# Second LayerNorm's inverse deviation moved into the node factor behind the weight product, adjacency products in f16 halves, residual kept in SBUF

## What was changed

The inverse deviation rsd is positive and the same for all features of a node, so relu(v * rsd) = relu(v) * rsd, and it can stand behind the weight product. The change computes it for nodes on partitions (variance by one column per node tile) and multiplies it into the node factor dvl of layer 0. XH and XL hold the centred values. YH and YL are f16 and carry a power-of-two scale (yscale), made from a norm of the weights and a bound of the inputs (weight_norm on TensorE, feature_scale on VectorE); Z is scaled back by yback. The counts stay f16 in C16 and the identity is added there, so XT keeps its place and the store and reload of it are gone. The loops over layers are unrolled, banks of features and adjacency outputs are exchanged.

```diff
-        CF = at("CF", Z1, [NT, NP], F32R)
+        LNS = at("LNS", Z1 + 5024, [NP], F32)
-        YH = at("YH", Z4, [NT, D], F32R)
-        YL = at("YL", Z4 + 5120, [NT, D], F32R)
+        YH = at("YH", Z4, [NT, D], F16)
+        YL = at("YL", Z4 + 2560, [NT, D], F16)
...
# SyncE
-                sp.dma_start(C16[:, 0:NT - 1, :], c16_dram[:, 0:NT - 1, :]).then_inc(c16_in, 16)
-                sp.dma_start(C9[:, :], c16_dram[:, NT - 1, :]).then_inc(c16_in, 16)
-                sp.wait_ge(kan_copied, NG + 1)
-                sp.dma_start(x1_dram..., XT[:, :, 0:N]).then_inc(x1_out, 16)
-        sp.dma_start(XR[:, :, 0:N], x1_dram...).then_inc(xr_in, 16)
+                sp.dma_start(C16[:, :, :], c16_dram).then_inc(c16_in, 16)
...
# GpSimd
-                d = CF[:, t, t * P:(t + 1) * P]
-                nc.gpsimd.tensor_tensor(d, d.bitcast(F32), ident[:, :], ALU.add)
+                d = C16[:, t, t * P:(t + 1) * P]
+                nc.gpsimd.tensor_tensor(d, d, ident16[:, :], ALU.add)
...
# ScalarE
+            def gw_squared(l, out):
+                nc.scalar.activation(out, GWf, ACT.Square, accum_out=gsx[:, l, 0:1])
             def high_part(g):
-                act.wait_ge(ln_y, g + 1)
+                act.wait_ge(ln_dev, g + 1)
+            def deviations(i):
+                nc.scalar.activation(rsd[:, t], bank[:, VAR_BANKS[i], ...], ACT.Sqrt, bias=tiny[:, 1:2], scale=1.0 / D)
-                nc.scalar.mul(YH[:, t, :], bank[:, t % YB, :], dvc[:, t:t + 1])
+                nc.scalar.mul(YH[:, t, :], bank[:, YB + t % YB, :], dvl[:, l, t:t + 1])
-            def widen(t):
-                nc.scalar.copy(CF[:, t, :], src).then_inc(cf_copied, 1)
...
# VectorE
-            def inverse(g):
-                V.reciprocal(rst[:, g % 2, :], rst[:, g % 2, :])
-            def normalized(g):
-                for c in range(DC):
-                    ins = V.tensor_tensor(y, y, rst[:, g % 2, :], ALU.mult)
+            def inverse(i):
+                V.reciprocal(rsd[:, t], rsd[:, t])
+                dve.drain()
+                V.tensor_tensor(dvl[:, 0, t], dvl[:, 0, t], rsd[:, t], ALU.mult).then_inc(ln_inv, 1)
+            def feature_scale(l):                 # ten small steps on one or two columns
+                dve.wait_ge(gw_sums, l + 1)
+                ...
+                V.reciprocal(yback[:, l:l + 1], yscale[:, l:l + 1])
+                V.tensor_scalar(dvl[:, l, :], dvc[:, :], yscale[:, l:l + 1], None, ALU.mult).then_inc(gw_scale, 1)
             added(0)
             added(1)
             centered(0)
             centered(1)
+            feature_scale(0)
             squares_added(0)
             squares_added(1)
-            inverse(0)
-            normalized(0)
-            inverse(1)
-            copied(NG - 1)
-            split_low(0)
-            added(2)
-            normalized(1)
-            centered(2)
-            split_low(1)
-            squares_added(2)
-            inverse(2)
-            feature_low(0, 0), feature_low(0, 1)
-            normalized(2)
-            split_low(2)
+            dve.wait_ge(k_used, (NG - 1) * UNITS + RING + XL_FREE)
+            split_low(0)
+            split_low(1)
+            inverse(0)
+            copied(NG - 1)
+            added(NG - 1)
+            feature_low(0, 0)
+            centered(NG - 1)
+            feature_low(0, 1)
+            squares_added(NG - 1)
+            feature_low(0, 2)
+            split_low(NG - 1)
...
-                        V.tensor_tensor(Z[...], bank[:, YB + u % YB, 0:G], dvb[...], ALU.mult)
+                        V.scalar_tensor_tensor(Z[...], bank[:, u % YB, 0:G], yback[:, l:l + 1], dvb[...],
+                                               ALU.mult, ALU.mult)
# TensorE
+            def variances(i):
+                for t in range(t0, t1):
+                    ins = mm(bank[:, VAR_BANKS[i], t - t0:t - t0 + 1], LNS[:, t * P:(t + 1) * P], ones[:, 0:1],
+                             start=True, stop=True)
+            def weight_norm(l):
+                mm(bank[:, SUM_BANK[l], 0:2], ones[:, :], gsx[:, l, :], start=True, stop=True).then_inc(gw_sums, 1)
...
                     unit(g, u, turn_unit(n))
+                    if g == 2 and t == TURNS - 3:
+                        pe.wait_ge(kan_copied, NG)
+                        weight_norm(0)
+                        means(0)
+                        means(1)
...
-            means(2)
-            pe.wait_ge(xpads_zero, 2)
-            pe.wait_ge(kan_copied, NG + 1)
...
+                    for t in range(NT):
+                        pe.wait_ge(x_low, min(NG, -(-(t + 1) * P // G)))
+                        pe.wait_ge(y_low, t + 1)
+                        for c in range(DC):
+                            feature(t, c)
+                        if t == 1:
+                            pe.wait_ge(kan_copied, NG + 1)
+                            means(NG - 1)
+                        if t == LN_TILES[0][1] - 1:
+                            variances(1)
...
-                                ins = mm(bank[:, YB + u % YB, 0:G], Y[...], CF[:, j, g * G:(g + 1) * G], ...)
+                                ins = mm(bank[:, u % YB, 0:G], Y[...], C16[:, j, g * G:(g + 1) * G], ...)
+                        if u == 1 and l + 1 < LAYERS:
+                            weight_norm(l + 1)
```

More of the change, by code:

```diff
@@ L79 @@
 LATE_TURN = (1, 2, 2, 3, 3, 4, 5, 6)
+XH_FREE = 9
+XL_FREE = 14
+LN_TILES = ((0, 6), (6, 10))
+MEAN_BANKS = (4, 5, 0)
+VAR_BANKS = (6, 1)
+SUM_BANK = (7, 4, 4)
 def build(nc, x, xT, src_flat, dst_flat, WT, a_c, wk, gwT, gvec, outT):
     c16_dram = nc.dram_tensor("c16_scratch", (P, NT, NP), F16, kind="Internal").ap()
-    x1_dram = nc.dram_tensor("x1_scratch", (D, N), F32, kind="Internal").ap()
     with ExitStack() as ctx:
@@ L201, in build, with later_small @@
         assert base + 4 * z5[0] <= 229344, z5[0]
+        y5 = [used["iota"][0]]
+        def later_small(name, shape, dt=F32):
+            h = at(name, y5[0], shape, dt)
+            y5[0] = -(-used[name][1] // 8) * 8
+            return h
+        gsx = later_small("gsx", [LAYERS, 2])
+        gxw = later_small("gxw", [LAYERS - 1, 2])
+        gxj = later_small("gxj", [LAYERS - 1, 2, DC])
+        yscale = later_small("yscale", [LAYERS])
+        yback = later_small("yback", [LAYERS])
+        ywork = later_small("ywork", [2])
+        ywi = later_small("ywi", [2], I32)
+        dvl = later_small("dvl", [LAYERS, NT])
+        rsd = later_small("rsd", [NT])
+        assert y5[0] <= used["later"][1], y5[0]
         dT = at("dT", dvb_at, [2, P + 1], I32)
@@ L327, in build @@
         ln_var = sem("ln_var")
-        ln_y = sem("ln_y")
         x_high = sem("x_high")
         x_low = sem("x_low")
-        cf_copied = sem("cf_copied")
         cf_set = sem("cf_set")
         xpads_zero = sem("xpads_zero")
+        gx_set = sem("gx_set")
+        gw_squares = sem("gw_squares")
+        gw_sums = sem("gw_sums")
+        gw_scale = sem("gw_scale")
         gw_high = sem("gw_high")
@@ L737, in _ @@
             turn_high(NG * TURNS - 1)
[L739 to L744, removed]
+            def gw_squared(l, out):
+                act.wait_ge(gw_in, 16 * (l + 1))
+                nc.scalar.activation(out[:, :], GWf[:, :, :].rearrange("p c o -> p (c o)"), ACT.Square,
+                                     accum_out=gsx[:, l, 0:1]).then_inc(gw_squares, 1)
@@ L746, in high_part, with width @@
+            def width(g):
+                return min((g + 1) * G, N) - g * G
             def high_part(g):
-                act.wait_ge(ln_y, g + 1)
-                nc.scalar.activation(XH[:, :, g * G:(g + 1) * G], AGG[:, :, g * G:(g + 1) * G], ACT.Relu
-                                     ).then_inc(x_high, 1)
+                act.wait_ge(ln_dev, g + 1)
+                y = slice(g * G, g * G + width(g))
+                nc.scalar.activation(XH[:, :, y], AGG[:, :, y], ACT.Relu).then_inc(x_high, 1)
@@ L751, in squared @@
             def squared(g):
                 act.wait_ge(ln_dev, g + 1)
-                if g >= 2:
-                    act.wait_ge(ln_sqadded, g - 1)
-                nc.scalar.activation(sq2[:, 1 - g % 2, :, :], AGG[:, :, g * G:(g + 1) * G], ACT.Square).then_inc(ln_sqr, 1)
+                nc.scalar.activation(sqs[g][:, :, :], AGG[:, :, g * G:(g + 1) * G], ACT.Square).then_inc(ln_sqr, 1)
+            def deviations(i):
+                t = slice(*LN_TILES[i])
+                act.wait_ge(ln_var, i + 1)
+                nc.scalar.activation(rsd[:, t], bank[:, VAR_BANKS[i], 0:t.stop - t.start], ACT.Sqrt, bias=tiny[:, 1:2],
+                                     scale=1.0 / D).then_inc(ln_std, 1)
@@ L757, in _, with feature_high @@
+            def feature_high(l, t):
+                act.wait_ge(y_done, l * NT + (t + 1))
+                if l == 0:
+                    act.wait_ge(ln_inv, 1 if t < LN_TILES[0][1] else 2)
+                else:
+                    act.wait_ge(gw_scale, l + 1)
```

(166 more changed lines are left out.)

81 lines of the change are left out of this document (28 added, 53 removed).

## The program it belongs to

```python
h = relu(layernorm(x)); x = x + L0(h)            # attention, then splines
h = relu(layernorm(x)); x = x + L1(h)

def layernorm(x): return (x - mean(x)) / sqrt(var(x) + 1e-5)

def L1(x):                                       # A: counts of edges, plus loops
    for l in range(3):
        h = x @ W[l].T
        agg = segment_sum(h[src] * (dinv[src] * dinv[dst]), dst) + b[l]
        xn = (agg - mean(agg, 0)) * rsqrt(var(agg, 0) + 1e-5)
        x = relu(gamma[l] * xn + beta[l])
    return x
```

## The kernel as it stood

| | before |
|---|---|
| time, median of 3 (lowest to highest) | 662.9 us (662.31 to 663.33) |
| profiled execution, its own time | 661.48 us |
| its span | 659.7 us |
| mean granted TensorE clock | 0.957 of full speed |
| PE / weight load / VectorE / ScalarE / GpSimd busy | 91% / 65% / 71% / 56% / 5% |
| chain that ended last: spline product, adjacency product, weight product | 32%, 21%, 12% of the span |

### Profiler output for the unedited kernel

One profiled execution on the slowest core, in us unless ns is written; L12 is line 12 of the kernel. 1 busy time (PEld: TensorE's weight loads), 2 busy tenths in 40 slices (PEclk: granted clock), 3 DMA queues, 4 the chain that ended last, 5 costly groups with the idle time before them and its releaser, 6 DMA issues.

```text
span 659.7 us, 9148 instructions
## 1 busy us (share of the span) xinstructions
PE 601.7 (91%) x3641; PEld 431.0 (65%) x3641; DVE 466.3 (71%) x731; ACT 367.8 (56%) x487; POOL 35.0 (5%) x40
## 2 busy tenths in 40 slices
PE   3776797999999999999999999689999999999994
PEld 2545674555654555555555555368999899988993
DVE  7989998999668999996489755963445334452354
ACT  1797887766789998984698213158113313141121
POOL 2000510000000000000000002002200020000000
PEclk9897766999999999999999999899999999999998
DMA  8564400000040000000002000560100000003102
GB/s 289 195 192 130 202 1 0 2 0 2 1 156 0 2 1 1 0 1 1 1 0 65 1 0 1 189 230 1 64 1 1 0 1 1 0 0 101 54 39 116
DMA packets 11418, 33.75 MB, mean 51 GB/s; under 512 B 718, under 2 KB 1038, under 8 KB 11120
## 3 DMA queue, kind: packets, MB, share of 16 engines
q1 hardware_dynamic: 11376, 33.17, 14.3%
HBM read 24.78 MB, written 8.40 MB: 50 GB/s over the span
## 4 chain that ended last, share of the span: by engine, by line
PE 66%; DVE 3%; ACT 0%; DVEq 0%; issue 0%
PE bank L1518 32%; PE bank L1593 21%; PE bank L1562 12%; DVE XL L1239 1%; PE bank L1509 0%; DVE XT L1117 0%; DVE AGG L1233 0%; DVE AGG L1215 0%; DVE Z L1281 0%; ACT Z L808 0%; PE bank L1503 0%; DVE lnp L1202 0%; DVEq L1203 0%; DVE BHL L1102 0%; DVE kx L1070 0%
## 5 line engine op out<-in xcount | busy, mean ns | idle before, releaser
L1518 PE MATMUL bank<-BHL,WKh 128*128 128x418 f16 x1152 | 204.6, 339 | 1.2 <-DVE BHL L1102 1.2
L1518 PEld LDWEIGHTS bank<-BHL,WKh 128*128 128x128 f16 x1152 | 111.2, 97 | 94.6 <-DVE BHL L1102 1.6
L1593 PE MATMUL bank<-CF,YL 128*128 128x418 f32 x360 | 127.7, 355 | 0.0
L1593 PE MATMUL bank<-CF,YH 128*128 128x418 f32 x360 | 126.7, 352 | 0.0
L1294 DVE TENSOR_TENSOR Z<-bank,dvb 128x418 f32<-128x418 f32 x36 | 21.3, 593 | 69.1 <-PE bank L1593 69.1
L1593 PEld LDWEIGHTS bank<-CF,YL 128*128 128x128 f32 x360 | 67.7, 188 | 1.7
L1593 PEld LDWEIGHTS bank<-CF,YH 128*128 128x128 f32 x360 | 67.7, 188 | 1.0
L806 ACT ACTIVATE bnc<-bnm,tiny 128x1 f32<-128x1 f32 x12 | 3.5, 295 | 105.2 <-DVE bnm L1300 105.2
L1352 PE MATMUL bank<-OM,OR 128*128 128x160 f16 x320 | 32.2, 267 | 19.7 <-DVE OM L872 14.7
L1245 DVE SCALAR_TENSOR_TENSOR YL<-bank,dvc,YH 128x512 fp32r<-128x512 f32 x30 | 21.9, 747 | 38.5 <-ACT YH L787 38.5
L1562 PE MATMUL bank<-GWH,XH 128*128 128x512 f32 x120 | 48.3, 402 | 0.0
(11 more groups left out here) (203 smaller groups left out, 1027.0 us busy)
## 6 DMA issues: line engine op xcount, KB each, us to landing
WKf<-in_wk SPq DMA_DIRECT2D x9, 1024.0 KB, 5.4
c_scratch<-C SPq DMA_DIRECT2D x1, 3200.0 KB, 11.0
GWf<-in_gwT SPq DMA_DIRECT2D x3, 1024.0 KB, 5.3
C<-c_scratch SPq DMA_DIRECT2D x1, 2880.0 KB, 10.2
XT<-in_xT SPq DMA_DIRECT2D x1, 2500.0 KB, 8.8
x_scratch<-XT SPq DMA_DIRECT2D x1, 2500.0 KB, 16.0
XR<-x_scratch SPq DMA_DIRECT2D x1, 2500.0 KB, 9.2
outT<-Z SPq DMA_DIRECT2D x4, 625.0 KB, 3.1
```

The costliest lines, as they stand in the source:

```text
L1518: ins = mm(bank[:, 4 * (g % 2) + o, 0:G], lhs, rhs, start=(u == 0 and q == 0 and i == 0), stop=(u == UNITS - 1 and q == PAIR - 1 and i == 2))
L1593: ins = mm(bank[:, YB + u % YB, 0:G], Y[:, j, o * P:(o + 1) * P], CF[:, j, g * G:(g + 1) * G], start=(j == 0 and i == 0), stop=(j == NT - ...
```

## Timing with the edit

The kernel now needs 3.1% less time.

The changed kernel takes 642.4 us (641.5 to 642.9, four runs) where the kernel before takes 662.9 us (662.3 to 663.3): a ratio of 0.969, 95% interval 0.967 to 0.971, or 20.5 us less. The forecast was 642.7 us. The profiled execution took 641.5 us, with a span of 639.8 us and a mean granted clock of 0.963.

The account below looks back on a forecast made before the run. The prediction took the kernel to be bound by TensorE where the change acts, and summed 662.9 - 10.7 - 9.9 + 0.4 = 642.7 us, between 640.3 and 647.0 us.

Parts of the forecast that it names:

- The hole behind the spline product: Spline's end to first adjacency product: folding the inverse deviation and splitting earlier cuts 39.19 us to 28.5 us, 10.7 us less.
- The adjacency products: Three adjacency stages: all 720 products in f16 come every 177 ns instead of 191 ns, 9.9 us less.
- strongest way to a slower kernel: One adjacency stage: TensorE granted half its clock, some 42 us more, 685 us; chance of slower 0.02.
- the weight load as the reason for the slower fp32r pace: Adjacency products: loads of 188 ns against 97 ns in f16 set beside paces of 191 and 177 ns.
- Given back: Added on TensorE: three norm products and the earlier variance columns, about 0.4 us in all.
- the chain from 433.51 to 650.04 us: TensorE's chain of waits: only three weight products of 27.22 us and three adjacency products of 45.86 us.
- Off the path: Scalar steps for the scale, reload of the counts (10.2 us) and identity adds stay off; residual's reload was off already.

## Review

### Why the prediction was right in the total, and which step was wrong

The kernel went from 662.9 to 642.4 us. The forecast was 642.7 us, made of 10.7 us for the stretch behind the spline product, 9.9 us for the adjacency products, and 0.4 us given back. Both mechanisms are there, and each large term was met within 0.4 us. That the total is met within 0.3 us is in part luck: one term came out 0.4 us under the forecast and one 0.4 us over it, 0.5 us more was given back, 0.3 us less passed after the last product, and the medians of the times differ by 20.5 us where the spans differ by 19.9 us.

**The hole behind the spline product: foretold 10.7 us, found 10.3 us.** Before, TensorE waited behind the spline for the last third of its sum and for the LayerNorm. It was idle for 6.0 and 2.0 us, at a granted clock of 0.73 to 0.74 over 13 us. With the inverse deviation folded into the node factor, the first two thirds are split into their high and low parts while the spline still runs, and the weight product's first two tiles of 128 nodes (24 products, 5.47 us) cover the sum and the mean of the last third. From the spline's end to the first adjacency product it was 39.19 us, and is 28.90 us: 120 weight products at full clock, one mean (0.70 us) and four variance columns (0.79 us). With the earlier split in place, the later place of the last mean is the larger part of it: the changed kernel with its last mean taken before the first tile took 650.0 us, 7.6 us more. Of 7.2 us in its trace 4.4 us were idle time and 2.8 us products at half the clock behind it. The remaining 3.1 us come without that place. The Trainium skill, "TensorE: Matmul & The Clock Gate", section "What's actually happening", has the array at 1.2 GHz or 2.4 GHz by how busy it was; by that rule, the trace agrees, with products 0.43 us apart behind the hole and 0.23 us apart later.

**The adjacency products: foretold 9.9 us, found 10.3 us.** Three stages went from 45.86 to 42.43 us each. The pace foretold for f16, 177 ns per product of 418 columns, was read from the spline's products in the same trace, and was met. With the f16 products alone the kernel before came to 653.7 us, 8.8 us less: the three stages gave their 10.3 us, and the hole, which was still there, took some 2 us back. The hole's price varies even between executions of the same code: up to the first adjacency product, kernels with the code of the one before took 39.2, 39.2 and 40.8 us, while the changed kernel and two with its code there took 28.9 us each. So the 10.3 us of this part repeat, and those of the hole could be up to 1.6 us more. The forecast's strongest way to a slower kernel, half the clock in one adjacency stage, did not come: the three stages took 42.55, 42.55 and 42.43 us with their norm products.

**The step that failed: the weight load as the reason for the slower fp32r pace.** The prediction set the two loads, 188 and 97 ns, beside the two paces, 191 and 177 ns, as though the longer load held the product back. It doesn't. With fewer columns fp32r products came every 167, 145 and 121 ns, under the recorded load of 189 ns. With weights of 64 or 32 columns, whose loads are recorded at 135 and 109 ns, the pace at 418 columns stayed 191 ns. What sets the pace is in the products themselves: it falls with their columns, and fp32r ones (the four-byte format of the halves before) come 9 to 14 ns later than f16 ones at each of the four widths, at full clock. The total came out, since it used the measured pace of f16 products of the same width and not the load. By the Trainium skill's "TensorE: Matmul & The Clock Gate", section "Wait — 56ns, not 53.3ns?", products back to back at 2.4 GHz start their columns divided by 2.4 GHz and about 2.5 ns apart: an estimate of 176.7 ns for 418 columns, and the trace agrees for f16 with 177 ns. The fp32r products measured here are 14 ns slower than that rule, and the measurement decides. Why is left open. Each four-byte column might pass more slowly, or a fixed time be added to each product, and the experiments don't decide it. One rate of 0.457 ns a column fits the four widths within 2 ns but makes 234 ns of the weight product's 512 fp32r columns, which come every 227 ns. A fixed 12 ns over f16 fits the four within 3 ns, and the 512 too if f16 keeps its 0.42 ns a column; but with 128 moving columns the products came every 110 ns, far over what either makes of them (some 60 and 70 ns, estimates from the same rates). Whether the format of the weights or that of the columns matters was not tried either.

**Given back: foretold 0.4 us, found 0.9 us.** The norm products cost 0.24 us inside the stages. The spline's end came 0.7 us later, which I hadn't counted: the subtraction for the first layer's low weights runs on GpSimd earlier than before, and held one of VectorE's f16 products for 5.16 us instead of 1.03 us, so that the second mean's input came late and TensorE waited 0.35 us. With the subtraction moved to where VectorE idles, the wait was gone, the spline's products went on 0.6 us earlier behind the means, and the spline ended 0.7 us earlier. A smaller slip of the prediction bears on nothing in its sum: it has the chain from 433.51 to 650.04 us run through three weight products of 27.22 us, but the first of them has only 108 of its 120 products in there, 24.50 us.

**Off the path, as foretold:** the counts were in SBUF at 429.8 us and had their identity 6.5 us later, 12 us ahead of the first adjacency product; TensorE waits for neither them nor the scale steps. The residual's store and reload weren't waited for before, and were not tried by themselves.

**The main cause**, then, is in two near equal parts: 10.3 us for adjacency products that come every 177 ns in f16 instead of every 191 ns in fp32r, and 10.3 us for a LayerNorm that no longer leaves TensorE idle, and then at a lower clock, behind the spline product.

### What to carry to other kernels

Fold a positive factor of a row behind the product when its computation stands between two stages of TensorE, and let the first tiles that are ready cover what the last part needs: a hole of 4.4 us cost 7.2 us, since the clock fell with it. To price another data type, take the pace between starts of products of that type and width from the same trace; a recorded load that is longer than the pace proves nothing about what bounds it. Before an operation on GpSimd is moved earlier, look at what VectorE does at that time.

### What the hardware showed that I had not expected

- GpSimd's subtraction of two SBUF tiles (4.51 us) held VectorE instructions with two SBUF inputs for as long as it ran: an f16 product of 1.03 us took 5.16 us, and one of six columns 2.78 us instead of 0.17 us, while a reciprocal of one SBUF input took its 0.19 us in the same stretch. The Trainium skill, "GPSIMD Engine Reference", section "8. Key points", says that GpSimd shares its SBUF interfaces with VectorE and contends with instructions of two SBUF inputs; the traces agree. Other pairs were milder: beside the f16 identity adds a sum of 0.59 us took 0.82 us.
- The recorded length of an fp32r weight load, 188 to 190 ns, is no bound of the pace: with 128 moving columns products came every 110 ns with it, each load's record beginning some 80 ns before that of the last one ends. The Trainium skill, "TensorE: Matmul & The Clock Gate", section "Architectural detail: the array is 16× 32×32, not 1× 128×128", has products begin before the load is complete and loads pulled ahead; by that the load can overlap its neighbours, and the trace agrees as to the overlap.
- The price of the hole isn't fixed, even for the same code: from the spline's end to the first adjacency product it was 39.2 us in the kernel before and 40.8 us in another with the same code there, and 41.4 us with f16 products alone; in the last two the granted clock was 0.91 instead of 1.00 from 432 to 450 us, behind it.
